# Gathered rows for the last destinations in passes 2 to 7 of a graph network kernel

## The edit

The last 750 destinations are taken from gathered rows in passes 2 and 3 as well, and the last 1,000 in passes 4 to 7. Each of the passes 2 to 7 then has 11 dense units; the eleventh has 500 destinations in passes 2 and 3 and 250 in passes 4 to 7. Gathered tiles per pass go from 0 to 111 in passes 2 and 3 and from 111 to 145 in passes 4 to 7.
Batches have 5 tiles in passes 2 and 3 and 8 later, with three buffers instead of four. GpSimd issues the gathers of passes 2 and 3 between the products of the edge features, in a fixed order. SyncE stores the split rows from pass 1 on. The one-hot tiles are made when a batch first needs them, so most of them in pass 2. Edge groups come every 3 pieces, since passes 2 and 3 have 14 pieces less each. The PSUM word of the edge scale moves to another bank, with waits on what else uses that bank.

The core of the diff:

```diff
-    GPASS = 4
+    FROM = {2: 22 * SD_, 3: 22 * SD_, 4: 21 * SD_, 5: 21 * SD_, 6: 21 * SD_, 7: 21 * SD_}
     NUG = 11
     PCG = NUG * PIECES
-    NODEG = SD_ * UNITS[NUG][0]
     SPLITG = 45 * P
-    GTILES = [(g, j) for g in range(NG) for j in range(J)
-              if P * g - MARGIN + PARTS[PART[j]][2] + WIN - PARTS[-1][2] > NODEG]
-    TILESB = 9
-    BATCHES = [GTILES[k:k + TILESB] for k in range(0, len(GTILES), TILESB)]
-    NBT = len(BATCHES)
-    GRING = 4
-    BASE = [PCS * (p - 1) if p <= GPASS else PCS * (GPASS - 1) + PCG * (p - GPASS) for p in range(1, LASTP + 2)]
+    FIRST = min(FROM.values())
+
+    def tiles_from(node):
+        return [(g, j) for g in range(NG) for j in range(J)
+                if P * g - MARGIN + PARTS[PART[j]][2] + WIN - PARTS[-1][2] > node]
+
+    GTILES = tiles_from(FIRST)
+    KEPT = len(GTILES) - len(tiles_from(max(FROM.values())))
+    TILESB = {p: 5 if p < 4 else 8 for p in FROM}
+    BATCHES = {p: [tiles_from(FROM[p])[k:k + TILESB[p]] for k in range(0, len(tiles_from(FROM[p])), TILESB[p])] for p in FROM}
+    BASE = [0]
+    for p in range(1, LASTP + 1):
+        BASE.append(BASE[-1] + (PCG if p in FROM else PCS))
...
+        TBSUMS = TB[:, NP - 4 * P:NP]
+        for p in FROM:
+            if p < 4:
+                k = 2 * MOST + 4 * EWD
+                GROWS[p] = [AT[:, k:k + 5 * P], TB[:, 3120:3120 + 5 * P], TB[:, 3120 + 5 * P:3120 + 10 * P]]
+        assert k + 5 * P <= NP and 2 * MOST + 2 * OWD <= 3120 and 3120 + 10 * P <= T14
+        GROWS = {p: [t.bitcast(f16).rearrange("p (t f) -> p t f", f=2 * P) for t in r] for p, r in GROWS.items()}
...
-        SM = PS[:, 3072:3073]
+        SM = PS[:, 2048 + 300:2048 + 301]
...
+        GSEG = {p: [(FROM[p], SPLITG, PS[:, z:z + 512]), (SPLITG, N, PS[:, z + 512:z + 1024])]
+                for p, z in ((p, 2560 if p < 4 else 3072) for p in FROM)}
...
+        LATE_B = (2, 3, 4)
+
+        def order(p):
+
+            dense = [("dense", d) for d in range(NUG)]
+            k = 10 if p in LATE_B else 9
+            return dense[:7] + [("rows", 0)] + dense[7:k] + [("rows", 1)] + dense[k:]
+
+        ORDER = {p: order(p) for p in FROM}
+        ROWS_END = {p: [52, 72 if p in LATE_B else 66] for p in FROM}
+
+
+        GATHERED_AT = {}
+        for p in FROM:
+            first, step = (12, 2.6) if p < 4 else (12, 3.06) if p == 4 else (11, 2.8)
+            for k in range(len(BATCHES[p])):
+                GATHERED_AT[BASE[p - 1] + first + int(step * k)] = (p, k)
+        GORDER = [GATHERED_AT[n] for n in sorted(GATHERED_AT)]
+        SLOT_OF = {(p, k): k % 3 for p, k in GORDER}
...
+        HOT_CHUNKS, done_ = [], set()
+        for n in sorted(GATHERED_AT):
+            p, k = GATHERED_AT[n]
+            new_ = [t for t in BATCHES[p][k] if t not in done_]
+            if new_:
+                HOT_CHUNKS.append(((p, k), max(n - 6, BASE[p - 1] + 2), new_))
+                done_.update(new_)
...
+        def unit_subs(p, d):
+            s0, s1 = UNITS[d]
+            return s0, min(s1, FROM[p] // SD_) if p in FROM else s1
...
-        GATHERED_AT = {BASE[p - 1] + 14 + 19 * k // 5: (p, k) for p in range(GPASS, LASTP + 1) for k in range(NBT)}
-
-        EP = [PCS + 8 + g * (2 * PCS - 12) // (NG - 1) for g in range(NG)]
+        EP = [PCS + 8 + max(3 * g, g * (BASE[3] - PCS - 12) // (NG - 1)) for g in range(NG)]
+        assert EP[-1] < BASE[3] - 1
...
-        HOTS_AT = {BASE[GPASS - 1] + 3 * k + 2: k for k in range(NBT)}
...
-                        if GPASS <= p_ + 1 <= LASTP:
+                        if p_ + 1 in FROM:
...
+                    if k == 0:
+                        turns_ = sum(1 for p_ in FROM if p_ <= p and p_ % 2 == p % 2)
+                        pool.wait_ge(s_rst[p % 2], 16 * 2 * NU * turns_)
+                    if slot_before(p, k):
+                        pool.wait_ge(s_gs, slot_before(p, k))
+                    for e, (g, j) in enumerate(BATCHES[p][k]):
                         t = g * J + j
-                        g_.indirect_dma_start(out=GROWS[q % GRING][:, e, :], out_offset=None, in_=Rd[p % 2][:, :],
-                                              in_offset=bass.IndirectOffsetOnAxis(ap=srcI[:, t:t + 1], axis=0)).then_inc(s_gt[q % GRING], 16)
+                        g_.indirect_dma_start(out=GROWS[p][SLOT_OF[p, k]][:, e, :], out_offset=None, in_=Rd[p % 2][:, :],
+                                              in_offset=bass.IndirectOffsetOnAxis(ap=srcI[:, t:t + 1], axis=0)).then_inc(s_gt[SLOT_OF[p, k]], 16)
...
-                for g in range(NG):
-                    weighted(g)
-                pool.wait_ge(s_eam, NG + 1)
-                for p in range(GPASS, LASTP + 1):
-                    pool.wait_ge(s_rst[p % 2], 16 * 2 * NU * ((p - GPASS) // 2 + 1))
-                    for k in range(NBT):
+                steps = [(n - 3, "gathered", b) for n, b in GATHERED_AT.items() if b[0] < 4]
+                steps += [(EP[g - 2] + 2 if g > 1 else PCS + g, "weighted", g) for g in range(NG)]
+                for _, what, which in sorted(steps):
+                    if what == "weighted":
+                        weighted(which)
+                    else:
+                        gathered(*which)
+                for p, k in GORDER:
+                    if p >= 4:
+                        if (p, k) == (4, 0):
+                            pool.wait_ge(s_eam, NG + 1)
                         gathered(p, k)
-                    if p == 6:
-                        bias_5()
+                        if (p, k) == (6, len(BATCHES[6]) - 1):
+                            bias_5()
...
-                pe.wait_ge(s_gho, k + 1)
-                pe.wait_ge(s_gt[q % GRING], rows_gathered(p, k))
-                hots, row = hot_bytes(k), GROWS[q % GRING]
-                for e, (g, j) in enumerate(BATCHES[k]):
+                pe.wait_ge(s_gho, hots_needed(p, k))
+                pe.wait_ge(s_gt[SLOT_OF[p, k]], rows_gathered(p, k))
+                row = GROWS[p][SLOT_OF[p, k]]
...
+                p, i = place(EP[g - 1] if g else PCS + 6)
+                if i == 4:
+                    pe.wait_ge(s_c3, p)
+                if i > 4:
+                    pe.wait_ge(s_scale, p + 1)
...
+                        if n > EP[0]:
+                            pe.wait_ge(s_sce, sum(m < n for m in EP) + 1)
...
+                    if n == PCS + 6:
                         edge_scale(0)
```

More of the change, by code:

```diff
@@ L251, in build @@
         AS = [AT[:, k * MOST:(k + 1) * MOST] for k in range(2)]
[L252 to L256, removed]
+        z = 4 * MOST + 7 * P
+        GROWS = {p: [AT[:, z + k * 8 * P:z + (k + 1) * 8 * P] for k in range(3)] for p in FROM if p >= 4}
+        assert z + 3 * 8 * P <= NP
         TS = [TB[:, k * MOST:(k + 1) * MOST] for k in range(2)]
@@ L300, in reach, with hot_place, hot_tile @@
             return slice(0, WIN) if j == 0 else slice(PARTS[PART[j]][2], PARTS[PART[j]][2] + REACH)
[L302 to L315, removed]
+        HOTW = WIN - PARTS[-1][2]
+        HOTS = [(HR[:, :].bitcast(f8)[:, 2 * SD_ * QB * RING:], 93), (S5[:, :].bitcast(f8), 59), (RBW[:, NP:].bitcast(f8), 4)]
+        assert all(n * HOTW <= t.shape[1] for t, n in HOTS) and len(GTILES) <= sum(n for _, n in HOTS)
+        def hot_place(tile):
+            k = (GTILES.index(tile) - KEPT) % len(GTILES)
+            for e, (_, n) in enumerate(HOTS):
+                if k < n:
+                    return e, k
+                k -= n
+        def hot_tile(tile):
+            e, k = hot_place(tile)
+            return HOTS[e][0][:, k * HOTW:(k + 1) * HOTW]
         def hot_row(g, j):
@@ L340, in build @@
         AG1 = PS[:, 3584:3584 + 2 * SD_]
-        GSEG = [(NODEG, SPLITG, PS[:, 3072:3584]), (SPLITG, N, PS[:, 3584:4096])]
+        GSEG = {p: [(FROM[p], SPLITG, PS[:, z:z + 512]), (SPLITG, N, PS[:, z + 512:z + 1024])]
+                for p, z in ((p, 2560 if p < 4 else 3072) for p in FROM)}
         MS = PS[:, 2048:2048 + P + 1]
@@ L402, in build @@
         s_rst = [sem(f"split_rows_stored_{k}") for k in range(2)]
-        s_gt = [sem(f"tile_rows_gathered_{k}") for k in range(GRING)]
+        s_gt = [sem(f"tile_rows_gathered_{k}") for k in range(3)]
         s_gho, s_gs = sem("tile_hots_ready"), sem("tile_batch_summed")
@@ L422, in build, with placed, hots_needed @@
         PAIR = 2 * PIECES
[L424 to L429, removed]
+        LATE_B = (2, 3, 4)
[12 more added lines that the diff above has]
+        SLOT_OF = {(p, k): k % 3 for p, k in GORDER}
+        def placed(p, lo):
+            return P * lo[0] - MARGIN + PARTS[PART[lo[1]]][2]
+        NEEDB = {p: [max(k for k, ts in enumerate(BATCHES[p]) if any(placed(p, t) < hi_ for t in ts)) for _, hi_, _ in GSEG[p]]
+                 for p in FROM}
+        HOT_CHUNKS, done_ = [], set()
[5 more added lines that the diff above has]
+                done_.update(new_)
+        def hots_needed(p, k):
+            i = GORDER.index((p, k))
+            return sum(GORDER.index(c[0]) <= i for c in HOT_CHUNKS)
```

(109 more changed lines are left out.)

## The computation

```python
h = segment_sum(x[src], dst)                      # L0: one sum, then two matmuls
h = segment_sum((h @ W)[src] * norm, dst) + b     # L1: four times, relu between
agg = segment_sum(edge_norm * (h[src] + efeat @ We + be), dst)   # L2: one sum, with edge features
agg = segment_sum(x[src], dst) / max(cnt, 1)      # L3: two times, with two matmuls each
x = layernorm(x + network(x))                     # after each of the four
```

## Where the time went without the edit

| what | value |
|---|---|
| median of three runs | 2473.32 us (2470.36 to 2473.71) |
| profiled execution | 2478.2 us, span 2476.5 us |
| TensorE busy | 2380.1 us (96%) |
| VectorE busy | 1314.9 us (53%) |
| ScalarE busy | 592.6 us (24%) |
| GpSimd busy | 590.9 us (24%) |
| chain that ended last | TensorE 88%, VectorE 3%, DMA 3% |
| device memory | 419.51 MB moved, mean 169 GB/s |

### One profiled run, no edit

One profiled execution on the slowest core, in us unless ns is written; L12 is line 12 of the kernel. 1 busy time (PEld: TensorE's weight loads), 2 busy tenths in 40 slices (PEclk: granted clock), 3 DMA queues, 4 the chain that ended last, 5 costly groups with the idle time before them and its releaser, 6 DMA issues.

```text
span 2476.5 us, 39529 instructions
## 1 busy us (share of the span) xinstructions
PE 2380.1 (96%) x15863; PEld 1416.5 (57%) x15863; DVE 1314.9 (53%) x3611; ACT 592.6 (24%) x704; POOL 590.9 (24%) x563
## 2 busy tenths in 40 slices
PE   2889999999999999999999999999999999999998
PEld 1778899855555555555555544545555555555554
DVE  7887788577777666666666534342223121222223
ACT  3889899660000111111111100000000000000000
POOL 4000000011000011111111177306730377017700
PEclk9999999999999999999999999999999999999999
DMA  6726322346777666657666577656665666457653
GB/s 183 94 78 84 125 95 93 158 125 215 239 234 232 178 183 197 184 170 206 197 195 197 172 198 229 170 170 191 190 163 146 176 181 187 133 167 196 188 151 105
DMA packets 349843, 419.51 MB, mean 169 GB/s; under 512 B 140440, under 2 KB 330132, under 8 KB 346196
## 3 DMA queue, kind: packets, MB, share of 16 engines
q1 hardware_dynamic: 284296, 320.18, 46.3%
q10 hardware_dynamic: 50348, 65.65, 8.3%
q0 software_dynamic: 15008, 31.06, 4.7%
HBM read 353.78 MB, written 63.02 MB: 168 GB/s over the span
## 4 chain that ended last, share of the span: by engine, by line
PE 88%; DVE 3%; DMA 3%; SPq 2%; issue 1%; ACT 1%; DVEq 1%; ACTq 1%; POOL 0%; POOLq 0%
PE PS L1872 82%; PE PS L2063 1%; SPq L636 1%; DMA HR<-adjacency 1%; PE PS L2070 1%; PE PS L2071 1%; DMA edge_rows<-AT 1%; DVE TB L1102 0%; PE PS L2067 0%; PE PS L2068 0%; PE PS L2085 0%; DVE TB L1514 0%; PE PS L2026 0%; POOL AT L791 0%; PE PS L2013 0%
## 5 line engine op out<-in xcount | busy, mean ns | idle before, releaser
L1872 PE MATMUL PS<-HR,HN 128*128 128x500 fp8e3 (+1 forms) x4704 | 999.4, 369 | 1.6 <-DMA HR<-adjacency 1.6
L1872 PE MATMUL PS<-HR,AGN 128*128 128x500 fp8e3 (+1 forms) x4214 | 856.1, 353 | 6.9 <-DMA HR<-adjacency 5.4
L1872 PEld LDWEIGHTS PS<-HR,HN 128*128 128x128 f16 x4704 | 450.0, 97 | 488.0 <-issue 2.4
L1872 PEld LDWEIGHTS PS<-HR,AGN 128*128 128x128 f16 x4214 | 407.3, 97 | 379.7 <-issue 11.2
L863 POOL DMA_INDIRECT AT<-split_rows,srcI x333 | 320.9, 964 | 372.1 <-DMA split_rows<-AGN 147.8
L1872 PE MATMUL PS<-TB 128*128 128x245 f16 x1250 | 321.9, 277 | 26.7 <-DVE TB L1102 16.1
L870 POOL TENSOR_TENSOR AT<-AT,dstI 128x1088 f32<-128x1088 f32 x49 | 100.3, 2046 | 738.0 <-DVE mxe L1487 738.0
L1102 DVE TENSOR_TENSOR TB<-HN,HR 128x1240 f16<-128x1240 f16 x250 | 199.8, 799 | 0.0
L1735 ACT ACTIVATE SD<-VE 128x4 f32<-128x4 f32 (+2 forms) x39 | 8.1, 207 | 647.7 <-DVE VE L1407 647.7
L1102 DVE TENSOR_TENSOR TB<-iot,HN 128x640 f16<-128x640 f16 x250 | 122.2, 489 | 62.9 <-PE PS L1872 62.2
L1362 DVE SCALAR_TENSOR_TENSOR AT<-PS,SC,TB 128x384 f32<-128x384 f32 (+20 forms) x42 | 18.7, 486 | 256.4 <-PE PS L1872 256.4
(11 more groups left out here) (267 smaller groups left out, 1944.5 us busy)
## 6 DMA issues: line engine op xcount, KB each, us to landing
HR<-adjacency SPq DMA_DIRECT2D x560, 437.5 KB
AT<-source_lanes ACTq DMA_DIRECT2D x49, 544.0 KB, 5.0
AT<-in_edge_attr_dram ACTq DMA_DIRECT2D x144, 128.0 KB, 3.1
adjacency<-HN SPq DMA_DIRECT2D x9, 1531.2 KB, 5.7
adjacency<-HR SPq DMA_DIRECT2D x8, 1531.2 KB, 5.6
adjacency<-TB SPq DMA_DIRECT2D x8, 1531.2 KB, 5.6
AT<-in_edge_attr_dram ACTq DMA_DIRECT2D x48, 160.0 KB, 4.1
split_rows<-HN SPq DMA_DIRECT2D x44, 128.0 KB
```

Of the source, the lines that this page charges most:

```text
L1872: return t_.matmul(out_, w, m, start=start, stop=True, skip_group_check=True)
```

## On the chip

Run time went down by 0.98%.

The changed kernel takes 2449.76 us (median of four runs, 2446.82 to 2450.70) against 2473.52 us of the kernel before: a ratio of 0.9902, with a 95% interval of 0.9890 to 0.9914. That is 24 us faster, where 52 were forecast, and outside the range.

What follows compares the result with a forecast made beforehand. TensorE was taken to bound the kernel: net savings of 17.3 us in each of passes 2 and 3 and 5.3 in each of 4 to 7, 56 us off, give 2417; with 4 us of new waits 2421 us, between 2411 and 2440.

Steps and rivals of the forecast that it cites:

- TensorE bounds the kernel: Passes 2 to 7: TensorE busy nearly throughout, so TensorE work removed counts, 56 us net, unless something else becomes the limit.
- all fit: Passes 2 and 3: GpSimd some 157 of about 280 us, VectorE 195 of 298, DMA 0.63 to 0.68; none becomes the limit.
- 4 us are allowed for new waits: Allowance of 4 us in all, given GpSimd's in-order queue and edge groups every three pieces instead of every 3.5.
- The rival named: GpSimd gathers and edge products block each other; TensorE waits some 2 us at 46 new batches, 92 us; no separate chance.
- Passes 4 to 7: Each pass saves 10.0 us by a narrower unit, adds 4.4 for 34 tiles and about 0.3 for own rows; net 5.3.

## Review

### Why the prediction was wrong

- **TensorE bounds the kernel, and the change takes work off it.** Right. The forecast said that a dense unit costs 21.2 us (500 columns) or 11.3 us (250), that a gathered tile costs two matmuls of 0.064 us, and that passes 2 to 7 lose 56 us of TensorE work net. In the trace TensorE's busy time in these passes fell by 57.5 us, the 250-column matmuls took 0.114 us and the gathered ones 0.065 us. The busy time after still holds some 5 us lost to half clock: with the waits below taken away the fall was 61.2 us, so the work removed was a little more than the forecast had.
- **GpSimd, VectorE and DMA "all fit", and 4 us are allowed for new waits.** Here it failed. TensorE's idle time in passes 2 to 7 grew by 28.1 us, from 20.5 to 48.7, so the passes shrank by 29.4 us in the profiles, and the medians by 23.8. The argument was made from busy sums: GpSimd at 157 of 280 us, VectorE and DMA with room. GpSimd's sum was too small, as a gather in a row occupies it for 1.25 us and not 0.96 (189 us by that price), but none of them filled up. What cost time was the order in single queues at single places, and that is not in a sum.
- **The main cause: waits at three places that the change's new instructions and new timing made, on queues whose entries come in the order of the program.** They hold 22.8 of the 28.1 us of new idle time: 6.9 at the start of pass 2, 7.3 for gathered rows in passes 2 and 3, 8.6 in pass 6. With the three edits for these places together the kernel took 2424.0 us, 25.7 us less than the changed kernel. That it stands only 3 us above the forecast of 2421 is in part luck: 10.5 us of new idle time are left in that run, not 4, and 5 us more work went than was summed up. One by one: leaving out seven bias additions of GpSimd in pass 6 gave 2439.2 us (10.6 less); issuing one store of rows three loads later gave 2442.2 us (7.6 less); moving the gathers of passes 2 and 3 up in GpSimd's order gave 2446.6 us (3.2 less, with overlapping intervals, so what this wait is worth by itself is not shown).
- **The rival named: gathers and edge products block each other on GpSimd, to 2510 us.** The mechanism was there, seven waits of TensorE with 7.3 us in sum, not 92. It was worth the least of the three (3.2 us when the gathers were moved up), and half of it came back as other waits in passes 2 and 3 then. The other two were not named: SyncE's new stores of split rows stand ahead of the loads of the matrix and wait for VectorE (6.9 us at the start of pass 2), and GpSimd's bias additions hold VectorE (8.6 us in pass 6).
- **Why VectorE was held.** One VectorE instruction took 14.38 us in the changed kernel while GpSimd did its additions, and 0.62 us with the additions left out. With the change in passes 2 and 3 alone another one was held, 13.43 us; that one was held too with the one store put later (14.96 us) and with the gathers moved up (14.98 us). Both have two inputs in SBUF; one with an input in PSUM ran beside the additions at its usual 1.13 us. The Trainium skill's page "SBUF — State Buffer", section "Who interferes with whom", says: "A DVE instruction with two SBUF inputs contends with a GpSimd instruction that reads SBUF"; its section "SBUF: two separate sides" says that whichever starts first gets the shared ports for the whole instruction and the other blocks. The trace agrees on which instructions are held. It differs on how long: the held one waited not for one addition of 2.06 us but for nearly all of the seven. It differs on who comes first as well: in the last two of these runs the record of the VectorE instruction, 0.56 us long elsewhere, begins 0.3 us ahead of the first addition, and it was held all the same.
- **Passes 4 to 7: 10.0 us less for the narrower unit, 4.7 more for tiles, 21 us in all.** Undoing that part alone gave 2464.9 us against 2449.8, so it is worth 15 us, with the collision of pass 6 in both kernels. The waits of TensorE at the ends of passes 4 to 6, 8.8 us in the changed kernel (3.1, 0.7, 0.9, 1.4 and 2.7), were absent when the part was undone. The pieces of the 250-column unit last about 1.6 us each (14 matmuls of 0.114 us), so a ring of four loads covers half the time it did. That this is the cause of these waits is argued from the traces; no run isolated it, and it stays open.
- **Clock.** Behind the two longest waits, of 6.9 and 8.6 us, the granted clock stood at 0.50, 1.2 GHz, for the first 2.8 and 4.4 us of work, and behind one of 3.0 us at 0.53 for 3.6 us: by estimate some 5 us in all that the forecast did not have. The Trainium skill's page "TensorE: Matmul & The Clock Gate", section "What's actually happening", has it that the clock falls to half when TensorE is idle and that work brings it back; the trace agrees.

### What to carry to other kernels

When TensorE is 99% busy, work taken off it is worth its full price only if each instruction that moves still has its turn in time: for every new entry in an in-order queue, ask what it waits for and what stands behind it, at the places where the other engines have their longest instructions. A sum of busy times cannot show this. A long run of GpSimd arithmetic has to be given a place of its own in a stretch where VectorE has no two-input work, and looked at again whenever anything moves it.

### What was not expected of the hardware

- Seven GpSimd additions in a row, 14.23 to 14.25 us, held a two-input VectorE instruction for 13.43 to 14.98 us in four kernels. VectorE did not get in between them, and a start 0.3 us ahead of them did not save it.
- A gather's busy time of 0.95 us is not its price: in an uninterrupted row the issues stand 1.25 us apart, with 0.30 us of idle time ahead of each. So 145 gathers occupy GpSimd for about 181 us by estimate, not the 139 us that its busy time shows.
